# Mamba towers: smoothed convolutions, spare scans first, 8 of 32 products on GpSimd

## What was changed

The pieces get new slots: the convolutions stand in every second slot from 5 to 15, with u and z between them, and the order of the six changes with them (`CONVS`). `POOLED` grows from 6 to 8 of 32 steps, at other places. VectorE's product with C becomes a function of its own (`weigh`); the one of the step ahead of a spare step comes after the spare step's scan (`DUE`), and the gate comes between the scan and the product of step 0. On TensorE all the pieces of a slot come ahead of the sum, where the second and later ones came behind it. The load of the next layer's input weights moves from group 7 to group 11.

```diff
--- before.py
+++ after.py
@@ -234,20 +234,25 @@
 
 
 PLAN = {
-    0: ["square", "scale"], 1: ["meansq", "kf0"], 2: ["o0", "xn"], 3: ["o1", "A"],
-    4: ["u0", "kf1"], 5: ["u1", "kf2"], 6: ["u2", "kb0"], 7: ["z0", "kb1"], 8: ["cf0", "kb2"], 9: ["z1"], 10: ["cf1"],
-    11: ["z2"], 12: ["cf2"], 13: ["cb0"], 14: ["cb1"], 15: ["cb2"], 17: ["silu"], 19: ["kD"],
+    0: ["square", "scale"], 1: ["meansq", "kf0"], 2: ["o0", "xn", "kb0"], 3: ["o1", "A"],
+    4: ["u0", "kf1"], 5: ["cf0", "kb1"], 6: ["u1", "kf2"], 7: ["cb0", "kb2"], 8: ["u2"], 9: ["cf1"], 10: ["z0"],
+    11: ["cb1"], 12: ["z1"], 13: ["cf2"], 14: ["z2"], 15: ["cb2"], 17: ["silu"], 19: ["kD"],
     20: ["xf"], 21: ["xb"], 22: ["df0", "df1"], 23: ["df2", "db0"], 24: ["db1", "db2"], 25: ["plus"],
     28: ["qf"], 29: ["qb"], 31: ["A>"],
 }
+POOLED = (6, 8, 10, 13, 17, 21, 23, 29)
 SPARES = (19, 27)
 IN_TURN = [n for n in range(STEPS) if n not in SPARES]
-POOLED = (6, 11, 16, 20, 23, 26)
+DUE = {n: [] for n in range(STEPS)}
+for _n in range(STEPS):
+    if _n not in POOLED:
+        DUE[_n + 1 if _n + 1 in SPARES else _n].append(_n)
 POOLS = len(POOLED)
 OUTS = ("o0", "o1")
 PER_LAYER = ("scale", "kf0", "kf1", "kf2", "kb0", "kb1", "kb2", "kD", "A", "A>")
 PAIRED = [name for slot in sorted(PLAN) for name in PLAN[slot]
           if name in OUTS or name == "meansq" or name[0] in "uzcxd" and name != "xn"]
+CONVS = [name for name in PAIRED if name[0] == "c"]
 
 
 def towers(nc, B, p, depth):
@@ -329,8 +334,8 @@
             return out
 
         FIRST = (
-            "scale", "kf0", "kf1", "kf2", "kb0", "kb1", "kb2", "kD", "A", "A>", "square", "meansq", "xn",
-            "u0", "u1", "u2", "z0", "z1", "z2", "cf0", "cf1", "cf2", "cb0", "cb1", "cb2", "silu", "xf", "xb",
+            "scale", "kf0", "kb0", "kf1", "kb1", "kf2", "kb2", "kD", "A", "A>", "square", "meansq", "xn",
+            "u0", "cf0", "u1", "cb0", "u2", "cf1", "z0", "cb1", "z1", "cf2", "z2", "cb2", "silu", "xf", "xb",
             "df0", "df1", "df2", "db0", "db1", "db2", "plus", "qf", "qb")
 
         def way(name):
@@ -408,7 +413,7 @@
                     if q == 7 and blk == 0 and not first_window(it):
                         sp.wait_ge(s["out_full"], 2 * it)
                         load_out(lay)
-                    if q == 7 and blk == NB - 2 and lay < depth - 1:
+                    if q == 11 and blk == NB - 2 and lay < depth - 1:
                         after = lay + 1
                         sp.wait_ge(s["z_full"], 3 * it + 6)
                         load_in(after)
@@ -548,6 +553,7 @@
                 elif last_window(b):
                     act.wait_ge(*product(b, SPARES[0]))
                 elif n == SPARES[0]:
+                    act.wait_ge(s["z_done"], 3 * b + 6)
                     act.wait_ge(s["conv_done"], 6 * b + 12)
                 else:
                     act.wait_ge(s["dtx_done"], 6 * b + 12)
@@ -606,7 +612,7 @@
                     act.activation(ucz[k][:, 2, chunk(c)], pair(name, blk)[:, 0:TN], ACT.Copy).then_inc(s["z_done"], 1)
                 elif name[0] == "c":
                     c = int(name[2])
-                    act.wait_ge(s["conv_full"], 6 * b + 3 * d + c + 1)
+                    act.wait_ge(s["conv_full"], 6 * b + CONVS.index(name) + 1)
                     if c == 0:
                         act.wait_ge(s["w_x_in"], 64 * lay + 64)
                         wait(act, s["sum_done"], STEPS * (b - 2) + NST * d + 1)
@@ -674,8 +680,15 @@
                     wait(dve, s["sum_done"], g - RING + 1)
                     out = G[:, n % RING, :] if d == 0 else G[:, n % RING, ::-1]
                     dve.tensor_tensor_scan(out, h, w, 0.0, ALU.mult, ALU.add).then_inc(s["H_done"], 1)
-                    return
-                dve.tensor_tensor_scan(h, h, w, 0.0, ALU.mult, ALU.add).then_inc(s["H_done"], 1)
+                else:
+                    dve.tensor_tensor_scan(h, h, w, 0.0, ALU.mult, ALU.add).then_inc(s["H_done"], 1)
+                if n == 0 and not first_window(it):
+                    gate(it - 1, blk + NB - 1)
+                for k in DUE[n]:
+                    weigh(it, k)
+
+            def weigh(it, n):
+                g, q = STEPS * it + n, n // GROUP
                 wait(dve, s["sum_done"], g - RING + 1)
                 if n % GROUP == 0 or n - 1 in POOLED:
                     dve.wait_ge(c_in[q % RING], 16 * (GROUPS // RING * it + q // RING + 1))
@@ -684,8 +697,6 @@
                                   decay(n).rearrange("p (c t) -> p c t", c=ND3),
                                   Cs[:, q % RING, n % GROUP, :].unsqueeze(1).broadcast_to([128, ND3, TN]),
                                   ALU.mult).then_inc(s["G_done"], 1)
-                if n == 0 and not first_window(it):
-                    gate(it - 1, blk + NB - 1)
 
             def gate(b, blk):
                 dve.wait_ge(s["sum_done"], STEPS * b + STEPS)
@@ -775,8 +786,8 @@
                 elif name[0] == "c":
                     c = int(name[2])
                     pe.wait_ge(s["u_done"], 3 * b + c + 1)
-                    pe.wait_ge(s["conv_diag"], lay * 6 + 3 * d + c + 1)
-                    to = claim_pair(name, blk, "conv_done", 6 * b + 3 * d + c + 1)
+                    pe.wait_ge(s["conv_diag"], lay * 6 + CONVS.index(name) + 1)
+                    to = claim_pair(name, blk, "conv_done", 6 * b + CONVS.index(name) + 1)
                     for j in range(4):
                         off = j if d == 0 else 2 * PAD - j
                         last = pe.matmul(to[:, 0:TN].rearrange("p (i t) -> p i t", t=SEQ), diag[:, d * ND3 + c, j, :],
@@ -807,14 +818,12 @@
                     if n + 2 in SPARES:
                         held[:] = [product(it, n + 2)] * 2
                     here = [at for at in pieces(n, it, lay, blk) if mine(at[0])]
-                    for at in here[:1]:
+                    for at in here:
                         piece(*at)
                     if n > 0:
                         sum_up(it, lay, blk, n - 1)
                     elif not first_window(it):
                         sum_up(it - 1, lay, blk + NB - 1, STEPS - 1)
-                    for at in here[1:]:
-                        piece(*at)
 
             for name in FIRST:
                 if mine(name):
```

## The program it belongs to

```python
def _causal_conv(x, w, b):
    y = jax.lax.conv_general_dilated(jnp.swapaxes(x, 1, 2), w[:, None, :], (1,), [(K - 1, 0)], feature_group_count=DI, dimension_numbers=('NCH', 'OIH', 'NCH'))
    return jnp.swapaxes(y, 1, 2) + b
...
    def step(h, inp):
        u_t, dt_t, B_t, C_t = inp
        dA = jnp.exp(dt_t[..., None] * A)
        h = dA * h + (dt_t * u_t)[..., None] * B_t[:, None, :]
        return (h, jnp.einsum('bdn,bn->bd', h, C_t))
...
def _ssm_dir(u, z, cw, cb, xw, dw, db, Al, Dv):
    uc = jax.nn.silu(_causal_conv(u, cw, cb))
    dbl = jnp.einsum('bld,ed->ble', uc, xw)
    dtr, Bm, Cm = (dbl[..., :R], dbl[..., R:R + N], dbl[..., R + N:])
    dt = jax.nn.softplus(jnp.einsum('blr,dr->bld', dtr, dw) + db)
    y = _selective_scan(uc, dt, -jnp.exp(Al), Bm, Cm, Dv)
    return y * jax.nn.silu(z)
...
    yf = _ssm_dir(u, z, cw, cb, xw, dw, db, Al, Dv)
    yb = _ssm_dir(u[:, ::-1], z[:, ::-1], cwb, cbb, xwb, dwb, dbb, Alb, Dvb)[:, ::-1]
    out = jnp.einsum('bld,ed->ble', yf + yb, opw)
```

## The kernel as it stood

| | |
|---|---|
| median of 3 runs | 20599.8 us (20596.56 to 20601.42) |
| the profiled execution's own time | 20595.05 us |
| its span in the profile | 20593.3 us |
| busy over the span | PE 85%, DVE 87%, ACT 62%, POOL 82% |
| one window, gate to gate (10023.44 to 10119.00 us) | 95.56 us |
| mean of one VectorE scan; product with C | 1954 ns; 1058 ns |
| mean of one GpSimd `W`; product with C | 2018 ns; 2013 ns |
| GpSimd once a layer: 6 convolution diagonals, 1 for D | 1041 ns each, 1476 ns |

### One profiled run, no edit

The page is one execution under the profiler, slowest core; times in us unless marked ns, Lnnn a source line. Parts: engine busy times, 40 slices in busy tenths (PEclk is TensorE's granted clock), DMA queues, the critical chain, the costliest instruction groups (busy, mean ns, idle before and its releaser), DMA issues. The chain is left out here.

```text
span 20593.3 us, 188123 instructions
## 1 busy us (share of the span) xinstructions
PE 17524.2 (85%) x54582; PEld 9774.3 (47%) x54582; DVE 17981.6 (87%) x12567; ACT 12731.8 (62%) x25437; POOL 16899.9 (82%) x9478
## 2 busy tenths in 40 slices
PE   6678888888888888888888888888888888888879
PEld 3344444444444444444444444444444444444446
DVE  5559999999999999999999999999999999999942
ACT  6646666666666666666666666666666666666621
POOL 5548888888888888888888888888888888888820
PEclk7789999999999999999999999999999999999989
DMA  1113333333333333333333333333333333333310
GB/s 57 46 54 103 100 102 102 100 103 102 100 103 101 101 102 101 100 102 102 101 102 102 101 101 102 100 101 103 100 102 103 98 103 102 101 102 102 100 37 4
DMA packets 950636, 1930.79 MB, mean 94 GB/s; under 512 B 119772, under 2 KB 136296, under 8 KB 949064
## 3 DMA queue, kind: packets, MB, share of 16 engines
q1 hardware_dynamic: 949608, 1918.75, 33.8%
HBM read 1902.09 MB, written 16.22 MB: 93 GB/s over the span
## 5 line engine op out<-in xcount | busy, mean ns | idle before, releaser
L455 POOL TENSOR_TENSOR tw_W<-tw_dtu,tw_Bs 128x864 f32<-128x864 f32 x6144 | 12272.7, 2018 | 957.5 <-DVE tw_E L678 735.3
L741 PE MATMUL tw_y<-tw_G,ident 128*128 128x512 f32 (+1 forms) x24576 | 10249.0, 544 | 1981.5 <-DVE tw_G L683 1265.1
L557 ACT ACTIVATE tw_E<-tw_dt,tw_A 128x288 f32<-128x288 f32 x17280 | 7743.8, 492 | 3305.5 <-DVE tw_G L683 3259.7
L678 DVE TENSOR_TENSOR_SCAN tw_E<-tw_E,tw_W 128x864 f32<-128x864 f32 x4608 | 9003.2, 1954 | 668.1 <-ACT tw_E L557 599.3
L741 PEld LDWEIGHTS tw_y<-tw_G,ident 128*128 128x128 f32 x24576 | 4468.1, 191 | 6879.2 <-issue 3495.2
L683 DVE TENSOR_TENSOR tw_G<-tw_E,tw_Cs 128x864 f32<-128x864 f32 x4608 | 4875.6, 1058 | 593.1 <-DVE tw_E L678 31.3
L464 POOL TENSOR_TENSOR tw_G<-tw_G,tw_Cs 128x864 f32<-128x864 f32 x1152 | 2318.8, 2013 | 994.1 <-DVE tw_G L676 986.4
L782 PE MATMUL tw_pairs<-tw_upad,tw_diag 128*128 128x288 f32 x9216 | 2467.0, 409 | 1.4 <-ACT tw_ucz L614 1.4
L676 DVE TENSOR_TENSOR_SCAN tw_G<-tw_E,tw_W 128x864 f32<-128x864 f32 x1152 | 2244.5, 1948 | 9.6 <-ACT tw_E L557 8.1
L782 PEld LDWEIGHTS tw_pairs<-tw_upad,tw_diag 128*128 128x128 f32 x9216 | 1742.8, 189 | 643.6 <-issue 4.8
L614 ACT ACTIVATE tw_ucz<-tw_pairs,tw_vecs 128x288 f32<-128x288 f32 x1152 | 576.3, 500 | 1878.1 <-PE tw_pairs L782 1878.1
(11 more groups left out here) (236 smaller groups left out, 11278.2 us busy)
## 6 DMA issues: line engine op xcount, KB each, us to landing
tw_Bs<-tw_kept SPq DMA_DIRECT2D x3072, 288.0 KB, 4.4
tw_Cs<-tw_kept SPq DMA_DIRECT2D x3072, 288.0 KB, 3.7
fm_Bs<-fm_kept SPq DMA_DIRECT2D x64, 288.0 KB, 4.3
fm_Cs<-fm_kept SPq DMA_DIRECT2D x64, 288.0 KB, 3.7
tw_w_in<-in_t_w_in SPq DMA_DIRECT2D x24, 576.0 KB, 4.8
tw_kept<-tw_dbc SPq DMA_DIRECT2D x384, 36.0 KB, 2.6
em_x<-in_xT SPq DMA_DIRECT2D x4, 1728.0 KB, 8.3
tw_w_out<-in_t_w_out SPq DMA_DIRECT2D x24, 288.0 KB, 4.0
```

Of the source, the lines that this page charges most:

```text
L455: pool.tensor_tensor(W[:, n % RING, :].rearrange("p (c t) -> p c t", c=ND3), dtu[blk % 2][:, d, :].rearrange("p (c t) -> p c t", c=ND3), B ...
L557: last = act.activation(decay(n)[:, chunk(c)], dt[blk % 2][:, d, chunk(c)], ACT.Exp, scale=A[:, d, c, n % NST:n % NST + 1])
L678: dve.tensor_tensor_scan(h, h, w, 0.0, ALU.mult, ALU.add).then_inc(s["H_done"], 1)
L741: last = pe.matmul(y[:, lo:hi], B.ident[:], G[:, n % RING, lo:hi], start=False, stop=(n == STEPS - 1), skip_group_check=True)
```

## Measured

The kernel now needs 4.2% less time.

The changed kernel takes 19734.72 us (19731.79 to 19736.23) against 20599.66 us (medians of four runs each), a ratio of 0.9581 (95% interval 0.9567 to 0.9595): 865 us less, 4.2%. The forecast was 19,840 us in a range of 19,600 to 20,130.

A forecast was written before the change was run, and what follows sets the result against it. VectorE was taken to bound the towers: 89.6 us of work plus 1.3 of stall make 91 us a window, 4.5 less, 192 times: 870 us. With 100 us given back, it predicted 19,840 us, range 19,600 to 20,130.

The forecast's parts named there:

- VectorE as the bound: In the towers, VectorE was taken as the bound, busy 700.68 of 750 us against GpSimd's 667.11.
- Two pooled steps more, 2.34 us a window: A pooled step holds VectorE 1.87 us instead of 3.04, so two more save 2.34 us a window.
- Hand-overs: Reordered spare scans and gate hide VectorE's scan-to-product hand-over of some 0.1 us four or five times: 0.4 us.
- VectorE's 1.66 us stall ahead of the scan of step 24: VectorE's 1.66 us wait for ScalarE's exp tile should go, both dt pieces of a slot now preceding the sum.
- Convolutions in every second slot, stalls of 1.3 us against 1.23 before: Steps 5 to 15: TensorE needs 32.7 us, VectorE 28.8; backlog passes the ring partly, 1.3 us of stalls against 1.23.
- A give-back of 100 us in the windows with new diagonals: In 24 windows building new diagonals GpSimd runs over by about 5 us, pooled products reach TensorE late; 100 us back.
- The sum: Per tower window: 92.3 - 2.7 = 89.6 us of work plus 1.3 of stall, 91 us, 4.5 less.
- the two named stalls of 1.23 and 1.66 us: VectorE's idle in a 95.56 us window before the change: two stalls, both for ScalarE's exp tile.

## Looking back

### Why the prediction was right, and where it was off

The main cause: VectorE sets the time of a tower window, and the change gave it 3.32 us less to do in a window and 1.14 us less to wait, 4.46 of 95.75 us. Over the 191 windows from the first gate to the last that is 852 of the 865 us gained. No part does that by itself. With the old pooled steps put back the kernel took 20015 us (280 more than the changed one), with the old slots of the convolutions 20059 (325 more), with only one of a slot's two dt pieces (the products that make dt) ahead of TensorE's sum 20063 (328 more), with the old order of spare scans and gate 19803 (68 more): 1,001 us in sum, more than the whole change brought. The two products that GpSimd took over, in the new set of pooled steps, brought 113 us in the kernel of before and 280 us beside the rest; the 280 hold one spare pair's hand-over as well, for the old set pools the step ahead of the second spare step.

**VectorE as the bound: right.** GpSimd is busy 730 of 750 us after the change and VectorE only 709, yet in 15,000 us of the towers no wait of VectorE is for GpSimd, and with two products fewer on GpSimd the kernel got slower. The 23 windows that build new diagonals are the exception, below.

**Two pooled steps more, 2.34 us a window: right as work, too much as time.** Beside the other parts they are worth 1.42 us a window, with the hand-over named above. VectorE's work shrinks more than its time does, since it meets the exp tile sooner: its waits are 2.26 us a window with eight pooled steps and 0.97 with six. The forecast had this as a stall of 1.3 us that stays, and counted it in the sum. The Trainium skill (GPSIMD Engine Reference, section "Elementwise — side-by-side cycle accounting") gives a two-input float32 operation 1.96 times the time on GpSimd that it takes on VectorE. This trace agrees: 2015 ns against 1056 for the product with C, a ratio of 1.91.

**Hand-overs (a product waiting for the scan right ahead of it) of 0.1 us, 0.4 us a window: mis-sized.** A product right behind the scan that it reads starts 2.06 to 2.09 us after the scan's start; an instruction that needs nothing from the scan starts 1.84 to 1.89 us after it. So a hidden hand-over is worth about 0.2 us, not 0.1, and VectorE's work falls by 0.99 us a window. What reaches the time is only 0.33 us, as the kernel with the old order shows: the gate, moved ahead of a product, now waits 0.25 us a window for TensorE's last sum, and the exp tile is waited for longer. Two errors of opposite sign left the term about right, by luck. The Trainium skill (VectorE: DVE Perf Modes, section "The DRAIN you can't avoid") reports a chain of eight copies that takes as long with a semaphore after each as with one at the end. Here a product that waits by semaphore for the scan right ahead of it starts 0.2 us later than an instruction that needs nothing from it, and the measurement decides.

**VectorE's 1.66 us stall ahead of the scan of step 24 should go, as both dt pieces of a slot precede the sum: right in the main.** It is 0.44 us now, and it is 2.28 us when one dt piece again stands behind the sum. ScalarE takes the pieces in program order ahead of the next exp, so a piece behind TensorE's sum holds up the decay: in that run ScalarE waited 1.82 us for it.

**Convolutions in every second slot, stalls of 1.3 us against 1.23 before: near in size.** In the steps with convolutions the ordinary window looked at has 0.93 us. The forecast gave the new slots no number of their own; they are worth 325 us. Without them, beside eight pooled steps, VectorE's steps 14 to 17 come 3.43 us apart, which is what one convolution and one sum take on TensorE.

**A give-back of 100 us in the windows with new diagonals: right.** They take 95.66 us and the others 90.69, so 23 of them (the forecast had 24) lose 114 us, of which 24 were there before the change (96.66 and 95.63); with the diagonals written in 4 of 128 columns the kernel took 19640 us, 95 less. The mechanism was named too: GpSimd's product of step 6 came 3 us late to TensorE, then the exp tile 3.23 us late to VectorE.

**The sum: some luck.** The forecast window is 89.6 us of work, 1.3 of stalls and 0.5 for the give-back; measured are 89.03 of work and 2.26 of waits. So 0.6 us too much work and 0.5 us too few waits nearly cancel. The work of before, 92.3 us, is also not what the two named stalls of 1.23 and 1.66 us leave of 95.56, which is 92.67. The window has a third stall, at step 14, which the forecast does not name; it delays a product by 0.38 us and makes up the difference:

```profile
10064.80 1.06 DVE L683 TENSOR_TENSOR tw_G<-tw_E,tw_Cs 128x864 f32<-128x864 f32 x1 [0.48 <-PE tw_y L741]
```

**Where the missing 105 us are.** The forecast window, rounded to 91 us and 0.5, is 0.2 us over the measured 91.29 (some 44 us). The window before was taken as 95.56 us from one pair of gates, where the mean is 95.75 (36 us). The rest is some 12 us of rounding in the forecast, 7 us ahead of the first gate, and some 6 us behind the last gate and between the profiled executions and the medians.

### To carry to other kernels

Where engines with in-order queues feed one another, work taken from the bounding engine comes back as waits at the next one in the chain, unless the other queues are smoothed with it: here the same move of two products was worth 113 us alone and 280 us beside the new slots, the new order on TensorE and the new hand-overs. Read the bound from who waits for whom, not from the highest busy share. Take the length of a repeated stage from many of its turns, and cost separately the turns that do more (here one window in eight).

### What was not expected of the hardware

In a window that builds new diagonals, TensorE stood idle 2.35 us for a late product of GpSimd, and its sum after that took 3.25 us instead of 1.61. The granted clock shows why; stretches of the changed kernel, PEclk in the third column from the end:

```profile
9999.00:10003.00 4.00, 1.68 (x7) 0.94 (x5) 3.87 (x4) 2.06 (x5) 4.00 (x4) 1.00 0.44 149
10003.00:10006.00 3.00, 2.98 (x4) 1.51 (x5) 2.75 (x2) 0.00 (x0) 3.00 (x3) 0.51 0.00 1
10006.00:10009.00 3.00, 3.00 (x11) 1.93 (x10) 0.00 (x0) 1.57 (x4) 3.00 (x3) 0.93 0.00 0
```

From 9999 to 10003 us it was 1.00. From 10003 to 10006 it was 0.51, the lower of its two levels (1.2 of 2.4 GHz), after TensorE had worked 1.68 of 4 us; from 10006 on it rose to 0.93. So the wait of 2.35 us cost TensorE another 1.64 us. The Trainium skill (TensorE: Matmul & The Clock Gate, section "What's actually happening") says that the clock is let through at half rate unless the engine has lately been busy, and the trace agrees.
